# Expert pages in two sets, packed weights for known groups, and the row maxima transposed in the projections' bank

### What is the reference?

```python
h = layernorm(x) * (1 + ca) + sa
q, k, v = split(h @ qkv_w.T + qkv_b); q, k = rope(q), rope(k)
attn = softmax(where(causal, q @ k.T * 8**-0.5, -1e9))
x = x + ga * ((attn @ v) @ proj_w.T + proj_b)
h = layernorm(x) * (1 + cb) + sb
probs = sigmoid(h @ router_w.T + expert_bias)          # 512 x 160
top_w, top_idx = top_k(probs, 8); top_w = 2.5 * top_w / sum(top_w)
routed = sum over the 8: top_w * (silu(h @ w_gate[e].T) @ w_down[e].T)   # 128 -> 64 -> 128
shared = silu(h @ w_gate_shared.T) @ w_down_shared.T
x = x + gb * (routed + shared)
```

### What does the change do?

The pages come in two sets: sequences 0 to 13 share 608 pages, sequences 14 and 15 have 224, and each set has 160 known pages, so there are 832 pages in 208 groups. Groups of known pages load their weights in one packed transfer of 256 KB in place of four of 96 KB. The first set's table is counted in turn 15, the second's among the groups. The first 30 groups are merged with the last routing, the last scatters and the shared expert, with one set of PSUM banks for gate and down. Output stores begin after 64 groups, 13 for each four. The transposes of the split maxima move from a turn's end to the start of the next, into the bank of the projections; the projections end at 0.84 of the turn, not 0.90.

```diff
-NPAGE = NE + NB * S * TOPK // P
 GRP = 4
-NGRP = NPAGE // GRP
-PCOL = -(-NPAGE // P)
+LATE = 14
+SPAN = S * TOPK // P
+NPAGE1 = NE + LATE * SPAN
+NPAGE = 2 * NE + NB * SPAN
+NGRP1, NGRP = NPAGE1 // GRP, NPAGE // GRP
+PCOL1 = -(-LATE * SPAN // P)
+PCOL = PCOL1 - (-(NB - LATE) * SPAN // P)
...
+PACK = GRP * INTER + GRP * D // 2
...
-PUTS = 68
+PUTS = 64
...
             def tr(e):
                 pre_d.wait(e, "xn", n)
+                wait(e, s_fina, n - 1)
...
-                if g < 2:
-                    wait(e, s_fina, n)
-                else:
-                    wait(e, s_mxd, n * 4 * UNITS + g - 1)
+                wait(e, s_mxd, n * 4 * UNITS + g - 1)
...
-            mx_b = MX[0][:, :].bitcast(BF16)
+            ma_b = MA[:, :].bitcast(BF16)
             def turn(e):
                 fin_d.wait(e, "m3", n)
+                pre_a.wait(e, "v", min(n + 1, NB - 1))
                 for j in range(3):
-                    last = e.transpose(mx_b[0:64, j * P:(j + 1) * P], rmax_part[:, j, :], identb)
+                    last = e.transpose(ma_b[0:64, j * P:(j + 1) * P], rmax_part[:, j, :], identb)
                 last.then_inc(s_finp, 1)
...
-            if nm is not None:
-                steps.append({"pe": turn, "act": keep, "sp": store})
...
+            def restart(e):
+                D_.wait(e, "open", n - 1)
+                e.wait_ge(s_ends, 16 * n)
+                e.memset(fill[:, :], 0.0).then_inc(s_new, 1)
+                e.memset(endp[:, then, :], float(NPAGE1 + NE)).then_inc(s_new, 1)
+                e.tensor_scalar(rows[:, now, 1, :], iota_e[0:1, :], float(P), float((NPAGE1 + 1) * P), ALU.mult, ALU.add) \
+                 .then_inc(s_new, 1)
+                e.wait_ge(s_new, 3)
...
+                _, end_turn, end_keep, end_store = max_end(i)
+                streams.append(([{"pe": end_turn, "act": end_keep, "sp": end_store}], 0.015, 0.015))
...
-                streams.append((pre(i + 2), 0.02, 0.90, 0.6))
-                streams.append((max_loads(i + 2, (0, 1)), 0.93, 0.96))
+                streams.append((pre(i + 2), 0.02, 0.84, 0.6))
+                streams.append((max_loads(i + 2, (0, 1)), 0.87, 0.92))
             if i == NB - 1:
                 streams.append(([gate_step(q) for q in range(4)], 0.05, 0.6))
+                streams.append((table(0), 0.55, 0.9))
...
+        def table(k):
+            n0, n1, c0, c1 = SETS[k]
+            ends, done = ends_bc[:, n0 * NE:n1 * NE], s_tabd[k]
+            if k == 0:
+                ends_junk, last_junk = work[:, 3:6, :], work[:, 2, :]
+            else:
+                ends_junk, last_junk = work[:, 0:1, :], work[:, 1, :]
+            ends_junk = ends_junk.rearrange("p a t -> p (a t)").bitcast(BF16)[:, 0:(n1 - n0) * NE]
+            last_junk = last_junk.bitcast(BF16).rearrange("p (c n) -> p c n", n=2 * NB)[:, :, 0:n1 - n0]
+            def load(e):
+                if k == 0:
+                    e.wait_ge(s_mxd, NB * 4 * UNITS)
+                    e.wait_ge(s_rest, 32 * NB)
+                    for w in "qk":
+                        e.wait_ge(s_store[w], 16 * 6 * NB)
+                else:
+                    ends_store(e, NB - 1)
+                e.wait_ge(s_ends, 16 * n1)
+                e.dma_start(ends, ends_d[0, n0 * NE:n1 * NE].partition_broadcast(P)).then_inc(s_tab[k], 16)
+            def count(e, c):
+                if c == c0:
+                    e.wait_ge(s_tab[k], 16)
+                    if k == 0:
+                        pre_a.wait(e, "k_2", NB - 1)
+                        pre_g.wait(e, "k_3", NB - 1)
+                    else:
+                        e.wait_ge(s_gbp, 4)
+                wait(e, done, 2 * (c - c0))
+                e.tensor_scalar(ends_junk, ends, page_no[:, c:c + 1], 0.0, ALU.is_le, ALU.add,
+                                accum_out=small[:, 0, c:c + 1]).then_inc(done, 1)
+                e.tensor_scalar(last_junk[:, c - c0, :], ends.rearrange("p (n k) -> p n k", k=NE)[:, :, NE - 1],
+                                page_no[:, c:c + 1], 0.0, ALU.is_le, ALU.add,
+                                accum_out=small[:, 1, c:c + 1]).then_inc(done, 1)
+            def expert(e):
+                e.wait_ge(done, 2 * (c1 - c0))
+                e.scalar_tensor_tensor(out=small[:, 2, c0:c1], in0=small[:, 1, c0:c1], scalar=-float(NE),
+                                       in1=small[:, 0, c0:c1], op0=ALU.mult, op1=ALU.add).then_inc(done, 1)
+                e.wait_ge(done, 2 * (c1 - c0) + 1)
+                e.tensor_scalar(table_i[:, c0:c1], small[:, 2, c0:c1], float(P), float((NE - 1) * P), ALU.mult, ALU.min) \
+                 .then_inc(done, 1)
+            def store(e):
+                e.wait_ge(done, TABDONE[k])
+                e.dma_start(table_d[c0 * P:c1 * P].rearrange("(c p) -> p c", p=P), table_i[:, c0:c1],
+                            allow_slow_non_contiguous=True).then_inc(s_tab[k], 16)
+            return [{"sp": load}] + [{"dve": lambda e, c=c: count(e, c)} for c in range(c0, c1)] \
+                + [{"dve": expert, "sp": store}]
...
+        TX = bank[0:2]
+        EARLY, SPREAD = 30, 42
+        def gt(G):
+            return bank[5] if G > EARLY and G % 2 else bank[2]
+        def yp(G):
+            return bank[6:8] if G > EARLY and G % 2 else bank[3:5]
+        def same_banks(G):
+            return G - 1 if G <= EARLY else G - 2
...
+        def entry(G):
+            if G < NE // GRP or NGRP1 <= G < NGRP1 + NE // GRP:
+                return None
+            return G * GRP - NE if G < NGRP1 else G * GRP - 2 * NE
+        def w_gate(G, j):
+            return w_in[:, G % DEEP, j, 0:INTER] if entry(G) is not None else \
+                w_flat[:, G % DEEP, j * INTER:(j + 1) * INTER]
+        def w_down(G, j):
+            half = slice(64 * (j % 2), 64 * (j % 2) + 64)
+            at = GRP * INTER + (j // 2) * D
+            return w_in[half, G % DEEP, j, INTER:WROW] if entry(G) is not None else w_flat[half, G % DEEP, at:at + D]
+        def weights_in(G):
+            return 16 * sum(1 if entry(g) is None else GRP for g in range(G % DEEP, G + 1, DEEP))
...
+            at = entry(4 * k)
+            if at is not None:
+                _, wrow = nc.values_load_multi_w_load_instructions(
+                    tab[0:1, bass.ds(at, 4 * GRP)], engines=[mybir.EngineType.SP],
...
+                if at is None:
+                    first = (G if G < NGRP1 else G - NGRP1) * P
+                    e.dma_start(w_flat[:, G % DEEP, 0:PACK], wpack[first:first + P, :]).then_inc(s_wl[G % DEEP], 16)
+                else:
+                    for j in range(GRP):
+                        e.dma_start(w_in[:, G % DEEP, j, :], wexp[bass.ds(wrow[g * GRP + j], P), :]) \
+                         .then_inc(s_wl[G % DEEP], 16)
...
             def gate(e, G=G - 1):
                 e.wait_ge(s_XT, G + 1)
-                e.wait_ge(s_wl[G % DEEP], 16 * GRP * (G // DEEP + 1))
-                wait(e, s_H, G - 1)
+                e.wait_ge(s_wl[G % DEEP], weights_in(G))
+                if G == EARLY + 1:
+                    e.wait_ge(s_shx, NB)
+                else:
+                    wait(e, s_H, same_banks(G) + 1)
...
             def down(e, G=G - 2):
                 e.wait_ge(s_H, G + 1)
-                wait(e, s_YD, G - 1)
-                wait(e, s_YA, G - 1)
+                if G == EARLY + 1:
+                    e.wait_ge(s_shx, NB)
+                    post_a.wait(e, "h2", LAST)
+                else:
+                    wait(e, s_YD, same_banks(G) + 1)
+                    wait(e, s_YA, same_banks(G) + 1)
...
         def experts(e, name):
             if name == "sp":
+                e.wait_ge(s_pv, 4 * NB)
                 for k in range(DEEP // 4):
                     b_load(e, k)
-                e.wait_ge(s_scat, 16 * NT * TOPK * NB)
+                e.wait_ge(s_scat, 16 * NT * TOPK * LATE)
                 for G in range(DEEP):
                     rows_in(e, G)
+                table_in(e, 0)
                 stored = 0
                 for k in range(DEEP // 4, NGRP // 4):
+                    if k == 6:
+                        run(name, e, table(1)[:1])
+                    if k == NE // GRP // 4:
+                        e.wait_ge(s_tab[0], 48)
+                    if k == 20:
+                        run(name, e, table(1)[1:])
+                        table_in(e, 1)
+                        e.wait_ge(s_tab[1], 48)
                     b_load(e, k)
-                    while PUTS + 7 * stored // 2 < 4 * (k + 1):
+                    while PUTS + 13 * stored // 4 < 4 * (k + 1) and stored < NB * NT:
                         put(e, stored)
                         stored += 1
                 for T in range(stored, NB * NT):
                     put(e, T)
                 for i in range(TILES):
                     e.wait_ge(s_o[i], 16 * NB * NT // TILES)
-            if name == "dve":
-                post_g.wait(e, "wts", LAST)
-                spread_rows(e)
```

(144 more changed lines are left out.)

16 lines of the change are left out of this document (8 added, 8 removed).

### What did one profiled run look like?

The page is one execution under the profiler, slowest core; times in us unless marked ns, Lnnn a source line. Parts: engine busy times, 40 slices in busy tenths (PEclk is TensorE's granted clock), DMA queues, the critical chain, the costliest instruction groups (busy, mean ns, idle before and its releaser), DMA issues.

```text
span 2596.6 us, 33316 instructions
## 1 busy us (share of the span) xinstructions
PE 1447.1 (56%) x10342; PEld 719.4 (28%) x10342; DVE 1188.1 (46%) x4186; ACT 757.1 (29%) x1599; POOL 1132.6 (44%) x1190
## 2 busy tenths in 40 slices
PE   3668677677776787677555537743333335554000
PEld 1223232233322332233222225532222223333000
DVE  3757557555665666665542353314211112124533
ACT  0144344333433443343333212212222223323000
POOL 1100544454444444444345450045445555455775
PEclk9987777677776776777766567866666666667555
DMA  4673444344443444443412129975556657776221
GB/s 141 207 237 101 125 129 133 106 128 129 130 118 114 137 126 122 127 128 115 127 47 88 50 71 286 288 214 182 157 182 188 185 183 236 219 233 191 66 68 57
DMA packets 291644, 380.99 MB, mean 147 GB/s; under 512 B 46457, under 2 KB 175627, under 8 KB 291340
## 3 DMA queue, kind: packets, MB, share of 16 engines
q1 hardware_dynamic: 234508, 267.65, 35.3%
q0 software_dynamic: 32768, 67.17, 8.7%
q10 hardware_dynamic: 24192, 44.05, 4.6%
HBM read 218.52 MB, written 160.18 MB: 146 GB/s over the span
## 4 chain that ended last, share of the span: by engine, by line
PE 28%; another core or an unknown queue 24%; DVE 21%; issue 8%; POOL 7%; SPq 5%; DMA 4%; ACT 3%; ACTq 0%; POOLq 0%; DVEq 0%
DVE masked L554 8%; POOL vh L1392 6%; PE bank L693 4%; PE bank L544 3%; SPq L1286 3%; PE bank L1345 3%; PE bank L1329 3%; PE bank L1310 2%; PE bank L424 2%; PE bank L868 2%; PE bank L630 2%; PE bank L490 1%; PE bank L435 1%; DMA prob<-pages 1%
## 5 line engine op out<-in xcount | busy, mean ns | idle before, releaser
L1392 POOL DMA_INDIRECT vh<-results,pos_all x512 | 496.0, 969 | 543.5 <-DMA results<-v_ext 280.4
L554 DVE CUSTOM_DVE_ANT_0 masked<-bank,cb_all 128x512 bf16<-128x512 f32 (+3 forms) x1024 | 444.7, 485 | 335.0 <-PE bank L544 244.7
L769 POOL DMA_INDIRECT pages<-h,pos_s x512 | 500.5, 977 | 161.7 <-issue 161.4
L657 ACT ACTIVATE prob<-bank 128x512 f32<-128x512 f32 x640 | 348.4, 596 | 581.2 <-PE bank L642 332.1
L1345 PE MATMUL bank<-prob,ke 64*128 64x128 f32 x1344 | 152.6, 358 | 424.6 <-ACT ke L1337 221.9
L544 PE MATMUL bank<-km,qm 64*128 64x512 bf16 (+3 forms) x1024 | 214.8, 366 | 179.2 <-DVE rmax L554 127.0
L1405 DVE TENSOR_REDUCE oT<-vh 128x128 f32<-128x1024 f32 x64 | 121.2, 1894 | 406.3 <-DMA out<-oT 353.4
L693 PE MATMUL bank<-prob,v_ext 128*32 128x512 f32 (+3 forms) x2048 | 252.4, 570 | 8.1 <-issue 6.2
L1345 PEld LDWEIGHTS bank<-prob,ke 64*128 64x128 f32 x1344 | 114.0, 237 | 465.2 <-ACT ke L1337 238.4
L630 PE MATMUL bank<-qe,ke 64*128 64x512 bf16 (+3 forms) x1024 | 174.3, 360 | 114.2 <-ACT prob L657 75.8
L1359 ACT ACTIVATE v_ext<-bank 128x256 f32<-128x256 f32 x280 | 95.2, 381 | 350.1 <-remote 208.6
(11 more groups left out here) (187 smaller groups left out, 1850.2 us busy)
## 6 DMA issues: line engine op xcount, KB each, us to landing
prob<-wexp SPq DMA_DIRECT2D x672, 96.0 KB
pages<-free_rows SPq DMA_DIRECT2D x42, 1024.0 KB
prob<-pages SPq DMA_DIRECT2D x168, 256.0 KB
results<-v_ext ACTq DMA_DIRECT2D x168, 256.0 KB
qm<-q_stacks SPq DMA_DIRECT2D x64, 256.0 KB
km<-k_stacks SPq DMA_DIRECT2D x64, 256.0 KB
qe<-q_stacks SPq DMA_DIRECT2D x64, 256.0 KB, 4.8
ke<-k_stacks SPq DMA_DIRECT2D x64, 256.0 KB, 5.8
```

The source lines that it names most:

```text
L554: last = e.tensor_tensor_reduce(out=masked[:, g % 2, c0:c0 + (i + 1) * P], in0=MX[g % 2][:, c0:c0 + (i + 1) * P], in1=mask_w[:, S - (i + 1 ...
L657: e.activation(prob[:, slot, :], ST[g % 3][:, :], ACT.Exp, scale=SCALE).then_inc(s_exa, 1)
L769: e.indirect_dma_start(out=pages, in_=h2[:, t, :], in_offset=None, out_offset=bass.IndirectOffsetOnAxis(ap=pos_s[:, t * TOPK + k:t * TOPK ...
L1392: e.indirect_dma_start(out=y8[:, i, k, :], out_offset=None, in_=results[0:ready * 4 * GRP * P, :], in_offset=bass.IndirectOffsetOnAxis(ap= ...
```

### How fast was the old version?

| | before |
|---|---|
| time, median of three | 2589.35 us |
| the profiled execution: its time, its span | 2607.27 us, 2596.6 us |
| TensorE busy | 1447.1 us (56%) |
| VectorE busy | 1188.1 us (46%) |
| ScalarE busy | 757.1 us (29%) |
| GpSimd busy | 1132.6 us (44%) |
| HBM read, written | 218.52 MB, 160.18 MB |

### What did the forecast say?

DMA was taken to set the expert groups' pace, with gathers almost alone at the end. Span 2562 against 2597 us, 35 less, plus about 15 from the turns, made 50 less: 2540 us, from 2450 to 2615.

### Did it help?

The edit cost 3.8% of the run time.

The changed kernel takes 2690.2 us, median of 10 runs, against 2590.76 us: ratio 1.0377, 95% interval 1.0347 to 1.0408. The forecast was 2540 us. Traced executions: spans of 2675.7 us after and 2596.6 us before. The one before was a long one of its kernel (2607.27 us against the median of 2590.76) and the one after a short one (2677.47 us), so the spans differ by 79 us where the medians differ by 99.

What follows compares the result with a forecast made beforehand.

Steps and rivals of the forecast that it cites:

- some 48 groups are done near 1600 us instead of 1700: After attention: experts start at about 1450 us with weights needing no table, so gathers begin 100 us earlier.
- about 15 us: In the 16 turns: 1 us a turn credited to the moved transposes and earlier loads, of a 7.8 us TensorE wait.
- the forecast's sum: From 1600 us: 377 us unknown groups, 108 us packed ones, 353 us overlapped gathers, then 123 us gathers; span 2562 against 2597.
- 40 packed ones at 2.7 us each, 108 us: After 1600 us: 40 packed groups load 768 of 896 KB, so take 2.7 us each, 108 us in all.
- the forecast's prices: After 1600 us: 3.14 us an unknown group, 2.7 us a packed one, 0.86 us an overlapped gather.
- the 100 us that were to pay for these groups: After attention: the early expert start lets gathers begin 100 us earlier.
- The way to the other side: Extra groups run at 5.3 us, early groups stall in order behind the last routing: 100 us more, 2640 us; slower had chance 0.15.
- the mixed pace: Expert groups running beside gathers: 5.3 us a group instead of 2.7.

### Why was the prediction wrong?

**The main cause.** The change makes the kernel 98 us slower (ratio 1.0377 on 2591 us) because the second page set brings 40 more expert groups that cost 80 us net: with those groups alone left out the kernel was 1.0070 of the kernel before. The changed turns cost about 41 us more: put into the kernel before by themselves they gave 1.0160. The two make 121 us if they add up, which no run with both undone has shown; by that sum everything else in the change, the early start and the packed weights among it, gives back about 23 us. No run took the early start and the packed weights apart.

**Step that failed first: "some 48 groups are done near 1600 us instead of 1700".** The sum took the 100 us after attention, with DMA engines at a fifth, as room in which groups run at their DMA pace. The trace after has the 48th group at 1686 us against 1701. The room is filled with 64 scatters, and while GpSimd issues them back to back, TensorE's signals come up to 25 us after its matmuls in the trace; the engines that wait for them stand, ScalarE 32 us in one piece. Without those scatters the 48th group starts at 1616 us, close to the forecast, and the kernel takes 74 us less; with additions on GpSimd in their place 69 us less. A low DMA share was read as free time; who is busy in that stretch of the kernel before (GpSimd, 28 to 33 us of each 50), and with what, was to be read too.

**The turns, "about 15 us" to the good, were on the wrong side.** The transposes' wait of 7.8 us did vanish from TensorE, but it was slack: with that move alone a turn went from 85.2 to 85.8 us, and with both parts to 87.7. The projections' earlier end alone makes the kernel 1.37% slower, the transposes' move alone 0.52%. With the projections ended earlier the key stores go out some 60 to 67 us into a turn, not 69, and the first of the next loads at about 70, not 76. Beside the turn's last scatters, between 65 and 80 us, all three compute engines stand, in the kernel before too, and with both parts that stand grows by 2.6 us a turn; that the stores and loads make it grow is not shown. Why the projections alone lengthen a turn by 2.2 us with only 0.9 us more of it is open.

**The added groups: count and price held.** By the forecast's sum the kernel would have ended 100 us earlier without them and ended 35 us earlier with them, so it put them at some 65 us net; 80 were measured. "40 packed ones at 2.7 us each, 108 us" was the DMA pace by bytes, without the gathers beside them: they took 200 us, 5.0 us each, beside 104 gathers, and 40 x 2.7 + 104 x 0.86 is 197. What was left at the 48th group was put at 840 us to the last group and ran 914 (1686 to 2600), with 468 gathers beside it and not 410; at the forecast's prices that makes 887, and the gathers after it took 76 us, where 123 were forecast. So what failed is the 100 us that were to pay for these groups, not their cost.

**The way to the other side was named, at 2640 us:** the added groups at the mixed pace, the early groups stalled. Both happened, with the turns on top, though the mixed pace is what the sum's own price for the gathers beside them already held. Its chance of 0.15 was too low because the early start was costed without what runs beside it. The early groups were not stalled by their order behind the last routing, as that sentence had it: the routing stayed in the run without scatters.

### What carries over to other kernels?

Before work is moved into a stretch where the large engines are idle, read which engine fills it and with what: time beside back-to-back indirect transfers is not free. Added work hides a backlog only for as long as the backlog doesn't wait for it: the gathers of the last two sequences stood 49 us for the second set's groups. A wait that goes from one engine is a gain only if the turn gets shorter with it. And where every engine stands, look for the signal that came last: the matmul that a wait names can be long done while its signal is not there.

### What did the runs show of the hardware?

While GpSimd issues indirect transfers back to back, here 32 of 0.96 us with 0.30 us between, TensorE, VectorE and ScalarE slow to single instructions and then stand, and resume 3 to 5 us after the last one. The 64 transfers beside the first expert groups cost 74 us, by a run without them; 64 additions of 1.04 us in their places cost about 5, less than the two runs' intervals can tell apart.

In the trace it is TensorE's signals that are late, the semaphore updates by which it tells that a matmul is done. In the kernel before, 285 of the 668 updates whose matmul ended less than 1.5 us after an indirect transfer began came over 1 us behind the matmul, and 7 of the 1409 others; of ScalarE's 1131 updates none did. Gathers do it as scatters do: beside the last gathers the last three groups of the kernel before need from 2390 to 2535 us, with ScalarE standing some 21 us at most steps, as here:

```profile
2490.91 0.66 ACT L1359 ACTIVATE v_ext<-bank 128x256 f32<-128x256 f32 x2 [22.56 <-remote]
```

The profile models the ends of matmuls, so it doesn't tell whether the matmuls or only their signals were late. Data alone is not the limit: the DMA queues of the changed kernel in the stretch of standing, 1582 to 1619 us (packets, MB, share), are

```profile
DMA packets 1297, 2.56 MB, mean 69 GB/s; under 512 B 481, under 2 KB 481, under 8 KB 1297
...
q0 software_dynamic: 865, 1.77, 13.9%
q1 hardware_dynamic: 288, 0.52, 4.6%
q10 hardware_dynamic: 144, 0.26, 1.9%
```

What in these transfers holds TensorE up stays open. The Trainium skill (SBUF — State Buffer, Who interferes with whom) describes VectorE holding up the descriptors that GpSimd writes. The hindrance here runs the other way, and shows at TensorE.
